# A transformer layer of causal attention and low-rank feed-forward, rewritten: head pairs, one score pass, transposed probabilities, token-major norms

## The chip, the cores and the metric

The kernel runs on the eight cores of one Trainium2 chip. Each core computes one of eight sequences of 2048 tokens with the same program; the cores exchange nothing. The time is device microseconds of the slowest core, from its first to its last instruction, as a median of several runs. A core has TensorE (PE, with the weight load PEld beside it), VectorE (DVE), ScalarE (ACT), GpSimd (POOL) and SyncE (SP, which here only issues transfers). Each engine works through its own list of instructions in order and waits on semaphores that the others raise.

## The reference

```python
# x: (8, 2048, 1024); H = 16 heads of 64
qkv = einsum('btc,oc->bto', x, w_qkv)             # q, k, v: (b, H, t, 64)
attn = einsum('bhqd,bhkd->bhqk', q, k) * 64**-0.5
attn = where(causal, attn, -inf)
a = clip(attn, -100, 100)
e = exp(a - max(a)); p = e / (sum(e) + 1e-6)
p = p + 1e-8; p = p / sum(p)
out = einsum('bhqk,bhkd->bhqd', p, v)             # back to (b, t, 1024)
x = layernorm(x + einsum('btc,oc->bto', out, w_proj))
P = einsum('bsd,dr->bsr', x, U1)                  # 1024 -> 256
Hh = gelu(einsum('bsr,rf->bsf', P, V1) + b1)      # 256 -> 4096
Q = einsum('bsf,fr->bsr', Hh, U2)                 # 4096 -> 256
x = layernorm(x + einsum('bsr,rd->bsd', Q, V2) + b2)
```

## The kernel before

Everything is kept feature-major: a tile has features on the partitions and tokens along its rows. Matmul operands are bf16, sums are f32 in PSUM, which is split in two tensors of four banks, `PS0` and `PS1`. Each engine has a function of its own (`pe`, `dve`, `act`, `pool`, `sp`) with its loops in the order of execution; semaphores with running counts tie them together.

The program has five stages that stand one behind the other:

- *Projections and the first score pass.* `pe` makes q and k of a head pair (line 262), with 64-row strips of scores pumped in between (line 238, a mask added by line 243). DVE reduces each strip to row maxima (lines 507 and 510), and nothing else of these scores is kept. Values follow (line 278), again with strips between. POOL's queue loads x and the weights as bf16.
- *The second score pass.* For one head after the other the scores are made again, transposed: keys on the partitions, queries along the row (line 313). A 65th row of the staged q carries the negative maximum, so that ACT's exponential (line 643) needs no other operand. The result is already the moving operand of the value matmul (line 329), which collects a head's 2048 queries in all four banks of `PS1`; a 65th column of ones gives the row sums. A logarithm and an exponential over one row of 1024 numbers (lines 622 to 627), a two-part split on DVE and three matmuls with one row (lines 339 to 343) spread the factors, and DVE scales (lines 532, 534).
- *Output projection* (line 406), with the residual sum (line 558) and matmuls with a column of ones for the sums of the norm (lines 379, 381).
- *Norm*: rows of 2048 numbers on ACT, spread by matmuls (lines 389, 391), then a subtraction and a multiplication over all of x on DVE (lines 571, 573).
- *Feed-forward* in two blocks of 1024 tokens (lines 429, 444, 455, 468; gelu in line 685), and the second norm like the first, followed by the store of `x_f`.

## Time and profile before

| | |
|---|---|
| time, median of 3 runs | 1689.88 us (1689.07 to 1692.29) |
| profiled execution, slowest core | span 1701.3 us, core 5 |
| the eight cores | 1681.1 to 1701.3 us, mean granted clock 0.73 to 0.74 |
| busy: PE, DVE, ACT, POOL | 1169.8 (69%), 658.4 (39%), 580.1 (34%), 44.6 us (3%) |
| matmuls | 4504 |
| chain that ended last | PE 58%, DVE 15%, ACT 13%, DMA 4% of the span |
| read from and written to HBM | 44.06 and 8.39 MB |

Busy time is the time in which an engine has an instruction in work; matmuls are pipelined, so that a busy PE is not a PE at its peak. The granted clock is the share of TensorE's full clock that the throttle lets through. "Idle before <- releaser" in a row is the time an engine stood still ahead of these instructions, with what ended it. All durations below are of the one profiled execution.

### The profile page before, as it was taken

To read this page: it belongs to the slowest core of one execution; us is meant where nothing else is said; L and a number is where in the kernel's file an instruction comes from. 1 tells how busy PE (TensorE), PEld (TensorE's weight loads), DVE (VectorE), ACT (ScalarE), POOL (GpSimd) and SP (SyncE) were. 2 spreads that over 40 slices of the span, in tenths; PEclk is the share of its full clock that TensorE was granted. 3 is DMA by queue.
4 is the path that set the end of the run, shared out by engine and by line. 5 is a ranking of instruction groups with operands and counts; after the bars stand their busy time and mean duration, and the time that the engine had idled before them with its cause. 6 is when DMAs were issued, how large, how long until landed. Compare 5 with 4: busy or idle time off the path is not lost.

```text
span 1701.3 us, 15682 instructions; the slowest of 8 cores (1681.1 to 1701.3 us)
## 1 busy us (share of the span) xinstructions
PE 1169.8 (69%) x4504; PEld 432.2 (25%) x4504; DVE 658.4 (39%) x1131; ACT 580.1 (34%) x660; POOL 44.6 (3%) x82
## 2 busy tenths in 40 slices
PE   0699998888888566666666666666660872899850
PEld 0233332222222222222222222222220320333310
DVE  0188887777677022222222222222240227011238
ACT  0111110000000455555555555555520132454450
POOL 3000000000000000000000000000020000000000
PEclk9999997776675766666666666666665765899965
DMA  9600000000000200000000000000049200000004
GB/s 141 107 1 1 1 1 1 1 1 1 1 1 1 38 13 13 13 13 13 13 13 13 13 13 13 13 13 13 1 145 180 27 7 0 0 1 0 1 0 197
DMA packets 23501, 44.08 MB, mean 26 GB/s; under 512 B 10368, under 2 KB 15488, under 8 KB 21376
## 3 DMA queue, kind: packets, MB, share of 16 engines
q0 software_dynamic: 20320, 26.22, 9.7%
q1 hardware_dynamic: 3104, 16.87, 2.7%
q8 instruction: 44, 0.72, 0.2%
q14 instruction: 33, 0.27, 0.1%
HBM read 44.06 MB, written 8.39 MB: 31 GB/s over the span
## 4 chain that ended last, share of the span: by engine, by line
PE 58%; DVE 15%; ACT 13%; issue 6%; DMA 4%; another core or an unknown queue 3%; POOL 1%; DVEq 0%; ACTq 0%; POOLq 0%; SPq 0%
PE PS L313 10%; PE PS L238 7%; PE PS L329 7%; PE PS L262 6%; PE PS L278 5%; ACT pt L643 5%; DVE mx_sb L510 5%; PE PS L406 4%; PE PS L444 3%; PE PS L455 3%; DMA wqk_bf<-wqkT 3%; DVE alo_sb L524 2%; PE PS L339 2%; DVE x_f L573 2%
## 5 line engine op out<-in xcount | busy, mean ns | idle before, releaser
L643 ACT ACTIVATE pt<-PS 128x1024 bf16<-128x1024 f32 (+7 forms) x384 | 283.6, 773 | 257.1 <-PE PS L313 171.7
L510 DVE TENSOR_REDUCE mx_sb<-PS 128x1 f32<-128x512 f32 (+3 forms) x576 | 317.9, 617 | 75.3 <-PE PS L238 59.7
L313 PE MATMUL PS<-qs,ks 65*128 65x512 bf16 (+3 forms) x640 | 241.1, 466 | 67.2 <-ACT pt L643 40.9
L238 PE MATMUL PS<-kp,qp 64*128 64x512 bf16 (+3 forms) x640 | 190.9, 400 | 54.2 <-DVE mx_sb L510 47.3
L329 PE MATMUL PS<-pt,vT_all 128*65 128x512 bf16 (+3 forms) x640 | 196.2, 428 | 0.0
L522 DVE CAST abf_sb<-lnw 1x1024 bf16<-1x1024 f32 x32 | 21.8, 681 | 437.2 <-ACT lnw L627 437.2
L262 PE MATMUL PS<-x_bf,wqk_bf 128*128 128x512 bf16 x512 | 124.7, 388 | 54.4 <-DMA wqk_bf<-wqkT 54.4
L339 PE MATMUL PS<-u_bf,vt_sb 1*64 1x512 bf16 x64 | 39.2, 616 | 172.1 <-DVE alo_sb L524 172.1
L313 PEld LDWEIGHTS PS<-qs,ks 65*128 65x128 bf16 x640 | 72.0, 117 | 231.8 <-issue 209.0
L406 PE MATMUL PS<-op,wpot 128*128 128x512 bf16 x256 | 72.0, 446 | 52.5 <-DMA wpot<-wpT 49.8
L278 PE MATMUL PS<-wv_bf,x_bf 128*128 128x512 bf16 x256 | 101.8, 570 | 0.0
L606 ACT ACTIVATE vT_all<-PS 128x1024 bf16<-128x1024 f32 x16 | 16.4, 1026 | 248.8 <-PE PS L278 248.8
L238 PEld LDWEIGHTS PS<-kp,qp 64*128 64x128 bf16 x640 | 47.1, 96 | 181.6 <-issue 169.4
L329 PEld LDWEIGHTS PS<-pt,vT_all 128*65 128x65 bf16 x640 | 79.3, 138 | 52.6 <-issue 31.3
L685 ACT ACTIVATE H_bf<-PS,b_sb 128x1024 bf16<-128x1024 f32 x64 | 71.1, 1113 | 42.1 <-PE PS L444 42.1
L532 DVE COPY ba_sb<-PS 64x512 f32<-64x512 f32 x64 | 44.4, 693 | 96.3 <-PE PS L343 96.1
L655 ACT ACTIVATE sqbf<-x_f 128x1024 bf16<-128x1024 f32 x32 | 32.6, 1053 | 135.3 <-DVE x_f L558 122.0
L585 DVE SCALAR_TENSOR_TENSOR x_f<-PS,b_sb,x_f 128x1024 f32<-128x1024 f32 x16 | 20.0, 1281 | 147.2 <-PE PS L468 146.7
L262 PEld LDWEIGHTS PS<-x_bf,wqk_bf 128*128 128x128 bf16 x512 | 47.4, 99 | 112.6 <-issue 67.4
L444 PE MATMUL PS<-P_bf,V_bf 128*128 128x512 bf16 x256 | 69.0, 396 | 4.5 <-ACT P_bf L678 4.5
L316 PE MATMUL PS<-M_TU,I_bf 128*128 128x128 bf16 x256 | 68.2, 266 | 0.0
L455 PE MATMUL PS<-H_bf,U_bf 128*128 128x512 bf16 x256 | 66.6, 383 | 2.0 <-ACT H_bf L685 2.0
(83 smaller groups left out, 972.2 us busy)
## 6 DMA issues: line engine op xcount, KB each, us to landing
x_f<-xT SPq DMA_DIRECT2D x8, 1024.0 KB, 17.9
out<-x_f SPq DMA_DIRECT2D x8, 1024.0 KB, 3.9
x_bf<-xT POOLq DMA_DIRECT2D x8, 512.0 KB, 26.0
wqk_bf<-wqkT POOLq DMA_DIRECT2D x8, 512.0 KB, 29.0
qs<-qp POOLq DMA_DIRECT2D x16, 256.0 KB, 3.0
ks<-kp POOLq DMA_DIRECT2D x16, 256.0 KB, 3.7
U_bf<-U POOLq DMA_DIRECT2D x5, 512.0 KB, 48.4
V_bf<-V POOLq DMA_DIRECT2D x5, 512.0 KB, 38.7
```

Source lines behind the costliest of these rows:

```text
L238: mm = e.matmul(PS[:, lo:lo + w], q_pairs[p2][prow:prow + 64, 128 * i:128 * i + 128], k_pairs[p2][prow:prow + 64, a:a + w], start=True, st ...
L262: mm = e.matmul(PS[:, 512 * n4:512 * n4 + 512], wqk_bf[:, cc * 2048 + woff:cc * 2048 + woff + 128], x_bf[:, cc * T + 512 * nn:cc * T + 512 ...
L278: mm = e.matmul(PS[:, 512 * hf:512 * hf + 512], x_bf[:, cc * T + 128 * tt:cc * T + 128 * tt + 128], wv_bf[:, cc * 1024 + 512 * hf:cc * 102 ...
L313: mm = e.matmul(PS0[:, lo:lo + w], k_stage[h % 2][:, 128 * j:128 * j + 128], q_stage[h % 4][:, cpos:cpos + w], start=True, stop=True)
L329: mm = e.matmul(PS1[0:65, pos:b], vT_all[:, 1040 * j + 65 * h:1040 * j + 65 * h + 65], pt_buf[j % 4][:, pos - 128 * j:b - 128 * j], start= ...
L339: e.matmul(PS1[0:64, a:a + 512], vt8_sb[0:1, 65 * h:65 * h + 64], u_bf[0:1, a:a + 512], start=False, stop=True, skip_group_check=True)
L406: mm = e.matmul(PS0[:, lo + 512 * n2:lo + 512 * n2 + 512], wp_ot[ot % 2][:, 128 * cc:128 * cc + 128], O_pairs[cc][:, c:c + 512], start=(cc ...
L444: mm = e.matmul(PS1[:, lo + 512 * hf:lo + 512 * hf + 512], V1_bf[rt][:, 128 * ft:128 * ft + 128], P_bf[rt][:, 512 * hf:512 * hf + 512], st ...
L455: mm = e.matmul(PS0[:, c:c + 512], U2_bf[:, f * RK + 128 * rt:f * RK + 128 * rt + 128], H_bf[f % 2][:, 512 * hf:512 * hf + 512], start=(f ...
L510: e.reduce_max(mx_sb[:, 4 * hh + cb:4 * hh + cb + 1], PS[:, lo:lo + w], axis=AX.X).then_inc(s_red, 1)
L643: e.activation(pt[:, c0:c0 + span], PS0[:, lo:lo + span], AF.Exp).then_inc(s_ex, 1)
L685: e.activation(H_bf[ft % 2][:, :], PS1[:, lo:lo + 1024], AF.Gelu_apprx_tanh, bias=b1_sb[:, ft:ft + 1]).then_inc(s_hb, 1)
```

## The change

The kernel is written anew. The heads go in eight pairs. One table, made by `make_plan`, holds a due time for every step of the attention part; each engine walks through that table and takes its own kinds of steps, so that one merged order holds for all. A step is one of: `mm` (two projection matmuls), `ev` (their eviction), `fill` (the scores of one query tile of 128 rows against up to 1024 keys, both heads), `scan`, `exp`, `alpha`, `scale`, `turn`, `av`, `ot`.

A query tile's scores now stand with queries on the partitions, in three PSUM buffers `PSS` of 1024 columns. One DVE instruction clips them, copies them to f32 in SBUF (`S`, two tiles deep) and keeps the row extreme (line 569); q is negated, so the extreme is a minimum. ACT exponentiates out of SBUF and keeps the row sum (line 653). DVE inverts the sum (line 579), POOL multiplies the probabilities in place (line 741, `P`, four tiles deep), and SP issues a transposing transfer that writes them with keys on the partitions (line 833, `PT`, two groups of two tiles deep). PE multiplies them with the values (line 454), for which the value projection is turned in the same way (line 842). The second score pass, the maxima's detour through PSUM, the logarithm and the spread factors are gone. The 1e-8 in the reference becomes one row, `cb`, which is added to the residual.

After the last scan the output projection works on tiles of 128 tokens with 1024 features along the row (line 547, PSUM buffer `PSS[0]`). DVE adds the residual, takes mean and variance with the statistics instructions (lines 596 to 602) and normalizes with two scalars a token (lines 610 to 615); POOL makes the root (line 787). The normalized rows are turned by SP for the feed-forward part, which runs in four blocks of 512 tokens (lines 489, 506, 518, 532) with the other eight projection tiles and the V2 tiles put between its steps by `late_plan`. The output is stored token-major.

The core of the diff:

```diff
+EARLY = 8
+
+
+ORDER = [[0, 1, 2, 3, 4, 5, 6, 7]] + [[0, 7, 1, 6, 2, 5, 3, 4]] * 7
...
+            half = 0.22 + pw / 960
+            key["fill", tau, c] = dve - 1.5 if prev is None else min(prev, dve - 1.0)
+            key["scan", tau, c] = dve
+            prev = dve + half
+            dve += 2 * half
...
+        act = max(act, dve, landed.get(tau - 4, 0.0))
+        key["exp", tau] = act
+        act += 2 * (0.37 + w / 1200)
+        act_end[tau] = act
+        dve += 0.15
+        key["alpha", tau] = act + 0.1
+        pool = max(pool, act + 0.3)
+        key["scale", tau] = pool
+        pool += 2 * (0.2 + w / 1150)
+        turn = max(turn, pool - (0.2 + w / 1150), av_end.get(g - 2, 0.0))
+        key["turn", tau] = turn
...
+    order = [("wp", t) for t in range(8)]
+    fill = {0: [("wp", t) for t in range(8, 12)],
+            1: [("v2", t) for t in range(0, 4)] + [("wp", t) for t in range(12, 16)],
+            2: [("v2", t) for t in range(4, 8)],
+            3: [("v2", t) for t in range(8, 12)]}
+    order += [("u1", 0), ("pb", 0)]
+    for n in range(4):
+        extra = fill[n]
+        gap = 26 // len(extra)
+        for f in range(33):
+            order.append(("ff", n, f))
+            if f >= 2 and (f - 2) % gap == 0 and (f - 2) // gap < len(extra):
+                order.append(extra[(f - 2) // gap])
+            if f == 30 and n < 3:
+                order.append(("u1", n + 1))
+            if f == 31 and n < 3:
+                order.append(("pb", n + 1))
+        order.append(("qe", n))
+    order += [("v2", t) for t in range(12, 16)]
+    return order
...
-                    mm = e.matmul(PS[:, lo:lo + w],
-                                  q_pairs[p2][prow:prow + 64, 128 * i:128 * i + 128],
-                                  k_pairs[p2][prow:prow + 64, a:a + w],
-                                  start=True, stop=True)
...
+        for _, kind, a in plan:
+            if kind == "mm":
...
+                for cc in (2 * part, 2 * part + 1):
+                    mm = e.matmul(PSP[:, :], W[p % 2][:, 384 * cc + woff:384 * cc + woff + 128],
+                                  x_bf[:, 4096 * n + 512 * cc:4096 * n + 512 * cc + 512],
+                                  start=(cc == 0), stop=(cc == NCC - 1))
...
+                if k >= 2:
+                    e.wait_ge(s_dv, k - 1)
+                for b in range(0, w, 512):
+                    bw = min(512, w - b)
+                    for h in range(2):
+                        r = 64 * h
+                        mm = e.matmul(PSS[(k + h) % 3][:, b:b + bw],
+                                      qT[p % 2][r:r + 64, 128 * i:128 * i + 128],
+                                      kT[p % 2][r:r + 64, a0 + b:a0 + b + bw],
+                                      start=True, stop=True)
+                        if b + 512 >= w and a0 + w <= 128 * i:
+                            mm.then_inc(s_fl, 1)
+                if a0 + w > 128 * i:
+                    for half2 in range(2):
+                        for h in range(2):
+                            r = 64 * h
+                            mm = e.matmul(PSS[(k + h) % 3][:, w - 128:w],
+                                          ML[r:r + 64, 128 * half2:128 * half2 + 128],
+                                          MR[r:r + 64, 128 * half2:128 * half2 + 128],
+                                          start=False, stop=True, skip_group_check=True)
+                            if half2 == 1:
+                                mm.then_inc(s_fl, 1)
+            elif kind == "av":
...
-                    mm = e.matmul(PS0[:, lo:lo + w], k_stage[h % 2][:, 128 * j:128 * j + 128],
-                                  q_stage[h % 4][:, cpos:cpos + w], start=True, stop=True)
-                    if cpos == 128 * j:
-                        mm = e.matmul(PS0[:, lo:lo + 128], I_bf[:, :], M_TU[:, :],
-                                      start=False, stop=True, skip_group_check=True)
...
+                    for h in range(2):
+                        mm = e.matmul(PSO[64 * h:64 * h + 64, a0:256],
+                                      V[p % 2][:, 128 * j + 64 * h:128 * j + 64 * h + 64],
+                                      PT[g % 2][h][:, 256 * j + a0:256 * j + 256],
+                                      start=(j == 0), stop=(j == 2 * gg + 1),
+                                      skip_group_check=True)
...
+                    if 32 * n + f >= 2:
+                        e.wait_ge(s_hb, 32 * n + f - 1)
+                    PH = (PSO, PSP)[f % 2]
+                    for rt in range(2):
+                        mm = e.matmul(PH[:, :], V1_bf[rt][:, 128 * f:128 * f + 128],
+                                      P_bf[rt][:, :], start=(rt == 0), stop=(rt == 1))
...
+    def out_tile_wp(e, t):
+        n = out_no["wp", t]
+        if n == 0:
+            e.wait_ge(s_dv, NITEM)
+        else:
+            e.wait_ge(s_ad, n)
+        e.wait_ge(s_ot, 56 + max(ORDER[7].index(b) for b in range(t // 2 + 1)) + 1)
+        for hf in range(2):
+            for p in range(8):
+                mm = e.matmul(PSS[0][:, 512 * hf:512 * hf + 512],
+                              O_T[p][:, 128 * t:128 * t + 128],
+                              wp_bf[:, 1024 * p + 512 * hf:1024 * p + 512 * hf + 512],
+                              start=(p == 0), stop=(p == 7))
...
+                for h in range(2):
+                    k = ITEM0[tau] + 2 * c + h
+                    if c == 0 and tau >= 2:
+                        e.wait_ge(s_ex, 2 * (tau - 2) + h + 1)
+                    e.wait_ge(s_fl, k + 1)
+                    col = 2 * (tau % 4) + h
+                    if c == 1:
+                        e.wait_ge(s_dv, k - 1)
+                    e.tensor_scalar(
+                        S[tau % 2][h][:, a0:a0 + w], PSS[k % 3][:, 0:w], -100.0,
+                        (BIG if c == 0 else macc[:, col:col + 1]), ALU.max, ALU.min,
+                        accum_out=macc[:, col:col + 1]).then_inc(s_dv, 1)
...
+            e.tensor_add(xt[t][:, :], PSS[0][:, :], xt[t][:, :]).then_inc(s_ad, 1)
+            e.wait_ge(s_ad, n + 1)
+            r = 12 * (n % 2)
+            e.bn_stats(bn[:, r:r + 6], xt[t][:, 0:512]).then_inc(s_bs, 1)
+            e.bn_stats(bn[:, r + 6:r + 12], xt[t][:, 512:1024]).then_inc(s_bs, 1)
+            e.wait_ge(s_bs, 2 * n + 2)
+            e.bn_aggr(mv[:, 2 * n:2 * n + 2], bn[:, r:r + 12]).then_inc(s_ag, 1)
...
+                for h in range(2):
+                    last = ITEM0[tau + 1] - 2 + h
+                    col = 2 * (tau % 4) + h
+                    e.wait_ge(s_dv, last + 1)
+                    if tau >= 4:
+                        e.wait_ge(s_al, tau - 3)
+                    e.activation(P[tau % 4][h][:, 0:w], S[tau % 2][h][:, 0:w], AF.Exp,
+                                 scale=-1.0, bias=macc[:, col:col + 1],
+                                 accum_out=ssum[:, col:col + 1]).then_inc(s_ex, 1)
...
-                        e.reduce_max(mx_sb[:, 4 * hh + cb:4 * hh + cb + 1], PS[:, lo:lo + w],
-                                     axis=AX.X).then_inc(s_red, 1)
...
+                for h in range(2):
+                    col = 2 * (tau % 4) + h
+                    e.tensor_scalar(P[tau % 4][h][:, 0:w], P[tau % 4][h][:, 0:w],
+                                    alf[:, col:col + 1], 1.0 / ACONST, ALU.mult,
+                                    ALU.mult).then_inc(s_sl, 1)
...
+            if kind == "turn":
+                tau = a[0]
+                i, g = tile(tau), tau // 2
+                if tau % 2 == 0 and g >= 2:
+                    e.wait_ge(s_av, g - 1)
+                for h in range(2):
+                    e.wait_ge(s_sl, 2 * tau + h + 1)
+                    pt3 = PT[g % 2][h][:, :].rearrange("p (j q) -> p j q", q=256)
+                    e.dma_start_transpose(
+                        out=pt3[:, 0:i + 1, 128 * (tau % 2):128 * (tau % 2) + 128],
+                        in_=P[tau % 4][h][:, 0:128 * (i + 1)]).then_inc(s_tr[tau % 4], 16)
+            elif kind == "vturn":
```

PE in the second score pass before (`qs`, `ks`: staged q and k; `pt`: exponentials):

```order
L313 MATMUL PS<-qs,ks 128x512
L316 MATMUL PS<-M_TU,I_bf 128x128
L313 MATMUL PS<-qs,ks 128x512 x2
L329 MATMUL PS<-pt,vT_all 65x384
L329 MATMUL PS<-pt,vT_all 65x512 x3
```

A query tile's scores and the value product of an earlier key tile take turns there, one head at a time. PE now, in the second head pair (`pss`, `pso`, `psp`: PSUM; `pt_73`, `pt_74`: turned probabilities of the two heads; `w_59`: projection weights):

```order
L422 MATMUL pss<-kt_55,qt_53 128x512 x4
L432 MATMUL pss<-mr,ml 128x128 x4
L400 MATMUL psp<-x_bf,w_59 128x512 x4
L454 MATMUL pso<-pt_73,v_58 64x256
L454 MATMUL pso<-pt_74,v_58 64x256
L454 MATMUL pso<-pt_73,v_58 64x256
L454 MATMUL pso<-pt_74,v_58 64x256
...
L400 MATMUL psp<-x_bf,w_59 128x512 x2
L422 MATMUL pss<-kt_55,qt_53 128x512 x4
```

Scores, projections of the next pair and value matmuls now share one list, in pieces of two to eight matmuls. ACT in the second score pass before:

```order
L643 ACTIVATE pt<-PS 128x1024
L643 ACTIVATE pt<-PS 128x896
L643 ACTIVATE pt<-PS 128x768
L643 ACTIVATE pt<-PS 128x640
L622 ACTIVATE u_bf<-PS 1x1024
L624 ACTIVATE lnw<-PS,cst 1x1024
L627 ACTIVATE lnw<-lnw 1x1024
```

The exponentials came out of PSUM, with the factors of half a head between them. ACT now, in the middle of the attention part (`p`, `s`: buffers of probabilities and scores):

```order
L653 ACTIVATE p_69,ssum<-s_61,macc 128x1152
L653 ACTIVATE p_70,ssum<-s_62,macc 128x1152
L633 ACTIVATE vt,vs<-psp 128x512
L653 ACTIVATE p_71,ssum<-s_63,macc 128x1280
L653 ACTIVATE p_72,ssum<-s_64,macc 128x1280
L659 ACTIVATE ot_47<-pso 128x256
```

The exponentials come out of SBUF, up to 2048 columns wide, and the evictions of the projections stand between them. PE in the feed-forward part before:

```order
L444 MATMUL PS<-P_bf,V_bf 128x512 x8
L455 MATMUL PS<-H_bf,U_bf 128x512 x4
L444 MATMUL PS<-P_bf,V_bf 128x512 x4
L455 MATMUL PS<-H_bf,U_bf 128x512 x4
L444 MATMUL PS<-P_bf,V_bf 128x512 x4
```

And now (`psp`, `pso`: the two gelu buffers; `hb`: gelu results):

```order
L506 MATMUL psp<-pb_127,V1a 128x512
L506 MATMUL psp<-pb_128,V1b 128x512
L518 MATMUL pss<-hb_123,U_bf 128x512 x2
L506 MATMUL pso<-pb_127,V1a 128x512
L506 MATMUL pso<-pb_128,V1b 128x512
L518 MATMUL pss<-hb_124,U_bf 128x512 x2
```

A step has half as many columns as before and two matmuls on each side of the gelu, where there were four.

## Rows read from the trace of the kernel before

**Rows 1.** Busy time in stretches of the span: engines, clock, DMA share, GB/s

```profile
75.00:251.00 176.00, 164.62 (x806) 63.52 (x806) 146.17 (x332) 27.63 (x27) 0.00 (x0) 1.00 0.00 1
252.00:546.00 294.00, 250.75 (x783) 76.30 (x781) 219.07 (x497) 16.58 (x17) 0.00 (x0) 0.68 0.00 1
572.00:1244.00 672.00, 447.32 (x1726) 176.10 (x1725) 143.80 (x186) 380.43 (x484) 14.32 (x28) 0.66 0.05 12
...
1450.00:1615.00 165.00, 151.22 (x639) 62.96 (x638) 18.14 (x15) 81.79 (x74) 0.00 (x0) 0.93 0.00 1
1615.00:1701.00 86.00, 26.31 (x83) 7.04 (x80) 51.12 (x35) 24.65 (x21) 0.00 (x0) 0.59 0.24 98
```

**Rows 2.** Groups of instructions by shape: DVE

```profile
L510 DVE TENSOR_REDUCE mx_sb<-PS 128x1 f32<-128x512 f32 x432 | 268.8, 684 | 68.1 <-PE PS L238 59.7 <-DVE m_all L494 6.1 <-PE PS L243 2.1
...
L510 DVE TENSOR_REDUCE mx_sb<-PS 128x1 f32<-128x128 f32 x48 | 11.7, 282 | 0.9 <-PE PS L243 0.8
...
L494 DVE TENSOR_REDUCE m_all<-mx_sb 128x1 f32<-128x3 f32 x64 | 7.1, 152 | 3.7 <-issue 0.2
...
L558 DVE TENSOR_TENSOR x_f<-x_f,PS 128x1024 f32<-128x1024 f32 x16 | 19.5, 1221 | 98.4 <-PE PS L406 98.4
```

**Rows 3.** The same: ACT

```profile
L655 ACT ACTIVATE sqbf<-x_f 128x1024 bf16<-128x1024 f32 x32 | 32.6, 1053 | 135.3 <-DVE x_f L558 122.0 <-DVE x_f L585 12.4 <-PE PS L381 0.9
...
L673 ACT ACTIVATE op<-x_f 128x2048 bf16<-128x2048 f32 x8 | 15.3, 1910 | 37.8 <-DVE x_f L573 37.8
...
L643 ACT ACTIVATE pt<-PS 128x512 bf16<-128x512 f32 x32 | 19.0, 594 | 0.4
...
L643 ACT ACTIVATE pt<-PS 128x128 bf16<-128x128 f32 x32 | 8.8, 275 | 5.8 <-PE PS L316 5.8
```

**Rows 4.** Instructions in order of time: PE, start and duration in us

```profile
248.28 0.49 PE L238 MATMUL PS<-kp,qp 64*128 64x512 bf16 x3
248.71 0.23 PE L243 MATMUL PS<-M_TL,I_bf 128*128 128x128 bf16 x1
248.87 0.28 PE L238 MATMUL PS<-kp,qp 64*128 64x256 bf16 x1
...
700.05 0.63 PE L339 MATMUL PS<-u_bf,vt_sb 1*64 1x512 bf16 x1
700.05 0.63 PE L341 MATMUL PS<-abf_sb,ones_row 1*64 1x512 bf16 x1
700.48 0.63 PE L343 MATMUL PS<-alo_sb,ones_row 1*64 1x512 bf16 x1
```

**Rows 5.** Groups of instructions by shape: POOL

```profile
L704 POOL TENSOR_SCALAR_AFFINE_SELECT I_f<-I_f 128x128 f32<-128x128 f32 x1 | 0.3, 292 | 0.2 <-POOL I_f L702 0.2
```

**Rows 6.** DMA: issues with KB each and median us to landing; one queue

```profile
qs<-qp POOLq DMA_DIRECT2D x16, 256.0 KB, 3.0
ks<-kp POOLq DMA_DIRECT2D x16, 256.0 KB, 3.7
...
qs<-mt_sb SPq DMA_DIRECT2D x16, 4.0 KB, 1.7
...
out<-x_f SPq DMA_DIRECT2D x8, 1024.0 KB, 3.9
...
q0 software_dynamic: 20320, 26.22, 9.7%
```

**Rows 7.** Instructions in order of time at the start: PE's first matmuls

```profile
15.12 0.59 PE L262 MATMUL PS<-x_bf,wqk_bf 128*128 128x512 bf16 x1 [15.12 <-DMA wqk_bf<-wqkT]
...
21.68 0.58 PE L262 MATMUL PS<-x_bf,wqk_bf 128*128 128x512 bf16 x1 [5.97 <-DMA wqk_bf<-wqkT]
```

**Rows 8.** Chain that ended last, output projection: start, us, what

```profile
1335.91 4.31 PE PS L406 x16
```

**Rows 9.** Instructions in order of time, feed-forward

```profile
1480.61 1.03 PE L444 MATMUL PS<-P_bf,V_bf 128*128 128x512 bf16 x4
...
1481.79 1.11 ACT L685 ACTIVATE H_bf<-PS,b_sb 128x1024 bf16<-128x1024 f32 x1 [0.61 <-PE PS L444]
```

1288 lines of the change are left out of this document (631 added, 657 removed).

## The prediction

> **What bounds the kernel now.** I read the busy time by stage first [rows 1]. No engine is full for long. In the first score pass (75 to 546 us) PE is busy 165 of 176 us and then 251 of 294 us, with DVE close behind. In the second pass (572 to 1244 us) the scores are made a second time: PE is busy 447 of 672 us, ACT 380, at a mean granted clock of 0.66. The feed-forward stage has PE at 151 of 165 us, and the last 86 us hold a norm in which DVE has 51 us and PE 26. The kernel is therefore bound by its stages standing one behind the other and, inside the second pass, by PE and ACT waiting for each other in turn. The second pass alone is 40% of the span. The reader should carry away two numbers: a PE order that is one long stream is busy 92 to 94% of its time (151 of 165, 165 of 176), an order of short answers only 57 to 67%.
>
> **The change, built up anew.** Nearly every instruction is new, so I don't subtract. I price the three parts of the new program: the start up to the end of head pair 0, seven equal head pairs, and what follows the last scan. A pair has 16 query tiles of width 128 to 2048, 17,408 columns a head, 34,816 a pair.
>
> *DVE per pair.* 48 scans out of PSUM. The old reductions give 282 ns at 128 columns and 684 at 512 [rows 2], so 1.05 ns a column and 148 ns fixed: 36.5 + 7.1 = 43.6 us. The running minimum that each scan also writes has no row: nothing, or one more short instruction (152 ns, the reduction over 3 columns), so 0 to 7.3 us; I take half, 3.6. With 16 reciprocals of 0.15 it makes 49.6 us.
>
> *ACT per pair.* 32 exponentials, now out of SBUF. From 1.053 us at 1024 and 1.910 at 2048 columns [rows 3]: 0.837 ns a column, 196 ns fixed, 29.1 + 6.3 = 35.4 us. The row sum they also write costs between nothing and the shortest row of ACT, 275 ns: 0 to 8.8, I take 4.4. Twelve evictions at 0.594 are 7.1, and eight of 256 columns at 0.38 (between the 128 and 512 rows) are 3.0. Sum 49.9 us.
>
> *PE per pair.* A 512 matmul costs 0.237 us (151.22 us for 639, [rows 1]). 96 projections are 22.8. The scores go as two heads on the two 64-row halves. [rows 4] show that such pairs run side by side: three matmuls of 512, 512 and 256 columns start within 0.43 us before the next line, where one after the other they would need 0.59. So 34 pairs of 512 are 8.1, 32 mask pairs 1.9. The last matmul writes two halves of the PSUM partitions; in [rows 4] L339 and L341, which do just that, both start at 700.05, and the third at 700.48. 72 such pairs of 256 columns are 8.5. A change between half and whole array costs about 0.10 us: L243, 128 columns, starts at 248.71 and its successor at 248.87, 0.16 against 0.06. The new order has 520 such changes, 6.5 us a pair. Sum 47.8 us at the full clock.
>
> *POOL per pair.* 32 in-place multiplications. The only rows of the kind are 128 columns in 292 ns [rows 5]. If all of that is fixed, a pair costs 9 us; if it all scales, 2.28 ns a column, 79 us. I take 292 ns plus the 1.05 ns a column of DVE: 46 us. The Trainium skill, GPSIMD Engine Reference, section on performance versus the Vector engine, puts elementwise work there at about 2.6 cycles of 1.2 GHz an element, and its engine selection table says one-input work runs at roughly line rate; by the first the pair would cost 75 us, by the second some 38 (estimates), and no row here decides.
>
> *Transposing transfers per pair.* 34,816 columns of 256 bytes and 0.5 MB of values: 9.4 MB, all on SP's queue. No transpose is in the trace. A plain SBUF copy of 256 KB takes 3.0 or 3.7 us against 1.7 for 4 KB [rows 6], so 1.3 to 2.0 us for the bytes, 202 to 131 GB/s; a store of 1 MB on SP's own queue lands in 3.9 us, 269 GB/s. That is 35 to 72 us; I take 50, nearer the two faster rows because many are in flight at once. The Trainium skill, DMA: Bandwidth & Descriptors, section on latency and other measured facts, gives 261 GB/s for transposes with a strided middle dimension, which would be 36 us (estimate).
>
> So five engines have 46 to 50 us each for a pair, and none is clearly late. What is added is waiting. A probability buffer is one of four. From the start of a 2048-column tile's exponentials to the landing of its transposes: 3.8 (two exponentials) + 0.3 + 2.4 (the first scaling) + 5.5 (both transposes at 190 GB/s) + 1.7 = 13.7 us, while four tiles take 12.5 us at 50 us a pair. The scan also waits for the exponential two tiles back, and behind a waiting transpose on SP the next transposes and the values' stand queued; PE's attention matmuls wait for those. I take 86% for the fullest engine, below the 92 to 94% of a plain stream and well above the 57 to 67% of [rows 1]: 50 / 0.86 = 58 us. Seven pairs: 406 us. Bounds 50 / 0.94 = 53 and 50 / 0.76 = 66.
>
> *Start.* The loads deliver 1 MB of bf16 in 6.5 us: the first x and weight pair is there at 15.1, the second at 21.7 [rows 7]. The new first unit needs 1.83 MB, at 20 us; with eight key matmuls and the evictions the first scan is at 26. The fourth quarter of x is there at 40. From then PE has 24 + 96 projections (28 us) and more than half of the pair's other 25 us: until 83 if nothing of pair 1 ran earlier; DVE alone would end at 45 + 21 = 66. I take 78 (70 to 83).
>
> *After the last scan.* The last exponentials, the reload of x and an addition on POOL put the first residual addition at +9 us. An output tile is 16 matmuls in one PSUM buffer, so each waits for the addition before: 4.31 us [rows 8] + 1.22 [rows 2] + 0.25. The eighth is ready at 9 + 1.5 + 6 x 5.8 + 4.3 = 50, and with 16 matmuls of U1 and two evictions the feed-forward loop starts at +55. A step there is four matmuls, 0.95 us. But the step's matmul must pass through ACT: 0.32 from its ideal end to ACT's start (1480.61 + 0.86 to 1481.79, [rows 9]), 0.68 for 512 columns (1.11 less 512 x 0.837), 0.15 back: 1.15. With two buffers the period is (1.15 + 0.43 + 0.43) / 2 = 1.0 us. 128 steps are 128 us, the matmuls put between 11 + 30 + 11 (U1, eight projection tiles, twelve V2 tiles at 0.237 a matmul). The end: last evictions and matmuls 2.1, four tiles of addition, statistics and norm at 3.6 on DVE, 1.3 for root and last norm, 3.9 for the store [rows 6]: 21 us. In all 55 + 180 + 21 = 256 us; the norms over whole rows of 2048 in the old kernel are gone, and DVE's 32 tiles at about 4 us lie beside PE's 180.
>
> **Sum.** 78 + 406 + 256 = 740 us on the scale of the profiled span of 1701.3; the median of the runs is 1689.9, 0.7% less, so **735 us**.
>
> **The rivals.**
> - *Everything fits.* The plan's order hides the waits, 53 us a pair, the loop after it at 0.92: 78 + 371 + 236 = 685, 680 us. For it: 0.94 in [rows 1]. Against it: the 13.7 us above.
> - *The transposes pace.* 131 GB/s, 72 us a pair, nothing beside it late: 78 + 7 x 75 + 256 = 859, 853 us. For it: all on one queue, in order.
> - *POOL paces.* 2.28 ns a column: 79 us a pair, 78 + 560 + 256 = 894, 888 us; the rule of 2.6 cycles named above leads here.
> - *The clock.* Fills are cut into short pieces between waits. At the second pass's mean clock of 0.66 PE needs 48 / 0.66 = 73 us, at 94% 77: 78 + 539 + 280 = 897, 891 us. Against it: where PE was one stream, the clock stayed at 1.00 (75 to 251 us) and 0.93 (1450 to 1615).
> - *Halves don't run together* on the new operands, so the change's pairing does nothing: PE 47.8 + 18.5 = 66, at 94% 71: 78 + 497 + 256 = 831, 825 us.
> - *Slower than before.* The transposes move in 256-byte pieces at the price of a packet on POOL's queue: 9.7% of 16 x 1701 us for 20,320 packets [rows 6] is 0.13 us each. 75.5 MB are 295,000 pieces; on 16 engines 2,400 us, and with start and end some 2,700 us. It decides from 1,360 us of transposes on, 74 ns a piece: then the total passes 1690. Against it: the 256 KB copies of 2 x 1.3 us already move faster.
>
> **How the numbers follow.** Chances: the forecast 0.50, everything fits 0.20, transposes 0.10, clock 0.07, POOL 0.06, halves 0.05, slower 0.02. The forecast's own bounds are 78 + 371 + 245 = 694 to 83 + 462 + 270 = 815. The range of 655 to 860 takes in most of the first rival, the transposes' and the halves'; the clock and POOL cases, half of the first rival's lower tail and the slow one lie outside, about 0.2. A change within 0.2% (about 3.4 us, what a measurement can tell) would need a pair of 195 us, which no case gives: 0.01. Faster 0.97, slower 0.02.
>
> **What would show it.** In the new profile: scans of 1.22 to 1.37 us at 1024 columns, exponentials of 1.05 to 1.33 at 1024, scalings of about 1.4, a transpose of 2048 columns landing within 5 us; DVE, ACT and PE each above 80% busy between 80 and 480 us, with a period of 58 us; clock near 1.00 there. A feed-forward step of 1.0 us, and 256 us from the last scan to the end. The forecast is wrong if one engine is above 95% and the others far below (one of the pacing rivals), if all of them are below 75% (waits in the four-buffer ring cost more than I gave them), or if PE's clock rests at its lower level in the attention stage.

## The result, and the profile after

The changed kernel takes **973.39 us** (median of 5 runs, 968.41 to 990.17), against 1690.43 for the kernel before on the same chip: a ratio of **0.574** (0.573 to 0.576). The direction was right. The time is 238 us above the forecast and outside the range of 655 to 860. Two of the five runs fell in a slower state, with a lower granted clock on the cores of one die; the ratio and all times of kernels below are of runs outside that state, where the median here is 970.75 us. The profiled execution has a span of 971.8 us on core 4.

On the axis of the forecast's sum, the parts came out so. A head pair begins with its first scan; the times are the starts of these scans in the trace.

| part | predicted | measured | difference |
|---|---|---|---|
| up to the first scan of pair 1 | 78 | 120.9 | +43 |
| pairs 1 to 6 | 6 x 58 = 348 | 120.9 to 599.0: 6 x 79.7 = 478 | +130 |
| pair 7, up to the end of the last scan | 58 | 102.8 | +45 |
| after the last scan | 256 | 270.0 | +14 |

The busy time in stretches shows where it lies. They are pair 0, pairs 1 to 6, pair 7, then the first output tiles, the feed-forward loop and the end, the counterpart of [rows 1]. The columns are the same: length, then PE, PEld, DVE, ACT and POOL with their instructions, PE's granted clock, the DMA engines' share, GB/s.

```profile
29.60:121.00 91.40, 65.12 (x389) 24.24 (x396) 44.06 (x112) 49.83 (x97) 30.53 (x30) 0.89 0.67 115
121.00:599.00 478.00, 311.20 (x2274) 118.31 (x2318) 264.36 (x673) 292.13 (x529) 230.28 (x203) 0.88 0.74 128
599.00:702.00 103.00, 38.21 (x289) 18.69 (x286) 48.95 (x121) 41.84 (x74) 46.03 (x45) 0.58 0.99 154
702.00:760.00 58.00, 39.87 (x203) 18.50 (x208) 26.43 (x39) 5.04 (x9) 31.00 (x24) 0.91 0.65 157
760.00:950.00 190.00, 170.94 (x720) 64.37 (x733) 87.13 (x117) 94.84 (x142) 86.45 (x71) 0.97 0.23 66
950.00:972.00 22.00, 7.27 (x16) 1.70 (x16) 14.25 (x21) 0.81 (x2) 4.58 (x8) 0.53 0.30 120
```

In pairs 1 to 6 no engine is near full: PE 65% (311 of 478), ACT 61%, DVE 55%, POOL 48%, the DMA engines 74%. Of the engines that the forecast had priced this is the case named at its end: all below 75%, waits. One list stands outside these columns, and it is the fullest: SP, which issues the transposes. Its issues, added up from the trace over the same six pairs, take 60.2 us a pair, 76%. One of them takes 1.13 us at least and 1.44 at the median. The first two lines below are nearly all that SP waited for in pairs 1 to 6 (total us, times, longest), the third is of the whole execution (shortest, median and longest issue in ns):

```profile
SPq L829 <- PE pso L454: 51.4, 18, 5.1
SPq L831 <- POOL p L741: 41.7, 20, 6.0
L833 SPq DMA_TRANSPOSE pt<-p x256: 1128/1442/12928, 32.1 to 722.7; - x128
```

The computing instructions cost about what was forecast, or less. Groups by shape, the counterparts of [rows 2, 3, 5]:

```profile
L569 DVE TENSOR_SCALAR_CACHE_REDUCE s<-pss 128x1024 f32<-128x1024 f32 x144 | 170.5, 1221 | 99.3 <-PE pss L422 71.2 <-ACT p L653 15.7 <-PE pss L432 12.4
L569 DVE DVE_READ_ACCUMULATOR s<-pss 128x1 f32 x256 | 21.2, 83 | 0.0
L653 ACT ACTIVATE p<-s,macc 128x1024 bf16<-128x1024 f32 x16 | 18.1, 1137 | 0.0
L653 ACT ACTIVATE p<-s,macc 128x2048 bf16<-128x2048 f32 x16 | 31.8, 1992 | 0.1
L653 ACT ACTIVATION_READ_ACCUMULATOR p<-s,macc 128x1 f32 x256 | 48.4, 189 | 0.0
L741 POOL TENSOR_SCALAR p<-p,alf 128x1024 bf16<-128x1024 bf16 x16 | 17.7, 1117 | 2.8 <-DVE alf L579 2.8
L741 POOL TENSOR_SCALAR p<-p,alf 128x2048 bf16<-128x2048 bf16 x16 | 31.4, 1974 | 33.7 <-DVE alf L579 33.7
```

A scan of 1024 columns is 1.22 us, an exponential 1.14, both inside the margins given, the scan at the lower edge; the scaling is 1.12 us, below the 1.4 forecast. The row minimum and the row sum come out through an instruction of their own, 83 and 189 ns, where I had allowed 0 to 152 and 0 to 275. By the busy columns a pair costs DVE 44.1 us (264.4 / 6; forecast 49.6), ACT 48.7 (49.9), POOL 38.4 (46) and PE 51.9 at a mean clock of 0.88 (47.8 at the full clock).

What the engines waited for in pairs 1 to 6 (total us, times, longest):

```profile
POOL p L741 <- DVE alf L579: 257.9, 67, 15.6
DVE s L569 <- PE pss L432: 110.7, 59, 10.8
ACT p L653 <- DMA pt<-p: 53.6, 9, 9.9
DVE s L569 <- PE pss L422: 52.9, 40, 5.2
PE pso L454 <- DMA pt<-p: 47.2, 8, 11.4
PE psp L400 <- ACT kt L639: 35.9, 24, 10.5
PE psp L400 <- ACT qt L639: 29.6, 17, 3.8
```

DVE waits for scores, so PE is late; but PE is idle a third of the time, and waits for ACT's evictions of q and k and for turned probabilities. How that comes about can be seen in one stretch of 10 us, the instructions in order of time:

```profile
308.45 1.99 ACT L653 ACTIVATE p<-s,macc 128x2048 bf16<-128x2048 f32 x1
308.93 0.60 PE L400 MATMUL psp<-x_bf,w 128*128 128x512 bf16 x2
310.44 1.99 ACT L653 ACTIVATE p<-s,macc 128x2048 bf16<-128x2048 f32 x1
312.43 0.58 ACT L639 ACTIVATE qt<-psp 128x512 bf16<-128x512 f32 x1
313.15 1.01 PE L400 MATMUL psp<-x_bf,w 128*128 128x512 bf16 x2 [3.62 <-ACT qt L639]
314.10 0.61 PE L422 MATMUL pss<-kt,qt 64*128 64x512 bf16 x2
315.04 0.69 DVE L569 TENSOR_SCALAR_CACHE_REDUCE s<-pss 128x512 f32<-128x512 f32 x1 [4.88 <-PE pss L432]
316.26 0.16 DVE L579 RECIPROCAL alf<-ssum 128x2 f32<-128x2 f32 x1
316.59 3.92 POOL L741 TENSOR_SCALAR p<-p,alf 128x2048 bf16<-128x2048 bf16 x2 [6.16 <-DVE alf L579]
```

At 309.5 PE has ended a projection unit. There is one projection buffer (`PSP`), and its eviction stands in ACT's list behind two exponentials of 2 us. PE waits 3.62 us, and the next score fill stands behind the waiting projection in PE's list. So DVE waits 4.88 us for that fill. Behind the waiting scan stands the reciprocal of a tile whose exponentials ended at 312.4; it runs at 316.26, and POOL gets that tile 4 us late, and with it SP, whose transpose follows the scaling. One short wait in PE's list has gone through DVE's and POOL's.

A second pattern comes once a pair. The next weights are issued on POOL's queue (L707, at 283.48 and five other places), and in pairs 1 to 5 a transpose issued within 2 us of them lands late. In pair 0 one lands late while the last of x and the next weights are loading, and in pair 7 issues stand still beside the loads for the later stages, on a larger scale. From the chains of waits (start, us, what) in pair 0, in pairs 1 to 6 and in pair 7:

```profile
36.13 8.53 DMA pt<-p
...
125.10 12.13 DMA pt<-p
205.23 9.15 DMA pt<-p
284.86 9.31 DMA pt<-p
364.21 9.62 DMA pt<-p
445.83 9.77 DMA pt<-p
...
603.34 12.93 SPq L833
616.38 8.91 SPq L833
```

The median landing of a transpose is 3.9 us. In pair 7 the DMA share is 0.99, and single issues on SP take 13 and 9 us.

### The profile page after: what moved, and what is told of

Same layout as the page of the kernel before. It is cut to its first block, busy times and chain, and to the rows that moved or that the text cites. A ratio compares the mean times of both kernels' runs of the same rounds, so it can differ in the third digit from the quotient of the medians.

```text
span 971.8 us, 14474 instructions; the slowest of 8 cores (954.2 to 971.8 us)
## 1 busy us (share of the span) xinstructions
PE 642.0 (66%) x3915; PEld 248.6 (26%) x3984; DVE 485.4 (50%) x1083; ACT 487.3 (50%) x852; POOL 436.6 (45%) x398
## 4 chain that ended last, share of the span: by engine, by line
PE 43%; SPq 15%; DMA 12%; issue 11%; ACT 10%; DVE 4%; POOL 4%; ACTq 0%; DVEq 0%; POOLq 0%
PE psp L400 13%; SPq L833 13%; DMA pt<-p 9%; PE pss L518 6%; PE pss L547 6%; ACT p L653 5%; PE pso L454 5%; PE pss L422 4%; POOL p L741 3%; PE psp L506 3%; PE pso L506 3%; DVE s L569 2%; SPq L842 2%; PE pss L532 2%; DMA x_bf<-xh 2%
## 5 line engine op out<-in xcount | busy, mean ns | idle before, releaser
L741 POOL TENSOR_SCALAR p<-p,alf 128x128 bf16<-128x128 bf16 (+15 forms) x256 | 296.1, 1172 | 387.4 <-DVE alf L579 387.2
L653 ACT ACTIVATE p<-s,macc 128x128 bf16<-128x128 f32 (+15 forms) x256 | 304.8, 1193 | 135.5 <-DMA pt<-p 90.1
L569 DVE TENSOR_SCALAR_CACHE_REDUCE s<-pss 128x1024 f32<-128x1024 f32 (+7 forms) x256 | 244.0, 989 | 220.1 <-PE pss L432 124.1
L400 PE MATMUL psp<-x_bf,w 128*128 128x512 bf16 x719 | 225.3, 424 | 120.8 <-ACT kt L639 39.0
L454 PE MATMUL pso<-pt,v 128*64 128x256 bf16 (+1 forms) x1152 | 100.3, 305 | 105.6 <-DMA pt<-p 99.3
L422 PE MATMUL pss<-kt,qt 64*128 64x512 bf16 (+3 forms) x640 | 105.7, 394 | 51.6 <-DVE s L569 50.6
L569 DVE TENSOR_SCALAR_CACHE_REDUCE s<-pss,macc 128x256 f32<-128x256 f32 (+7 forms) x128 | 99.4, 814 | 63.2 <-PE pss L432 63.0
L454 PEld LDWEIGHTS pso<-pt,v 128*64 128x64 bf16 x1152 | 61.8, 122 | 157.2 <-issue 152.7
L518 PE MATMUL pss<-hb,U_bf 128*128 128x512 bf16 x250 | 75.5, 381 | 12.6 <-ACT hb L694 6.7
L547 PE MATMUL pss<-wp_bf,ot 128*128 128x512 bf16 x251 | 61.3, 398 | 17.0 <-DVE xt L596 15.6
L579 DVE RECIPROCAL alf<-ssum 128x2 f32<-128x2 f32 x128 | 19.1, 159 | 63.2 <-ACT p L653 57.0
L547 PEld LDWEIGHTS pss<-wp_bf,ot 128*128 128x128 bf16 x256 | 25.2, 101 | 51.9 <-issue 26.7
```

The lines of the kernel that those rows point to most:

```text
L400: mm = e.matmul(PSP[:, :], W[p % 2][:, 384 * cc + woff:384 * cc + woff + 128], x_bf[:, 4096 * n + 512 * cc:4096 * n + 512 * cc + 512], sta ...
L422: mm = e.matmul(PSS[(k + h) % 3][:, b:b + bw], qT[p % 2][r:r + 64, 128 * i:128 * i + 128], kT[p % 2][r:r + 64, a0 + b:a0 + b + bw], start= ...
L454: mm = e.matmul(PSO[64 * h:64 * h + 64, a0:256], V[p % 2][:, 128 * j + 64 * h:128 * j + 64 * h + 64], PT[g % 2][h][:, 256 * j + a0:256 * j ...
L518: mm = e.matmul(PSS[1][:, 512 * rt:512 * rt + 512], U2_bf[:, 256 * ff + 128 * rt:256 * ff + 128 * rt + 128], H_bf[ff % 4][:, :], start=(ff ...
L547: mm = e.matmul(PSS[0][:, 512 * hf:512 * hf + 512], O_T[p][:, 128 * t:128 * t + 128], wp_bf[:, 1024 * p + 512 * hf:1024 * p + 512 * hf + 512],
L569: e.tensor_scalar(S[tau % 2][h][:, a0:a0 + w], PSS[k % 3][:, 0:w], -100.0, (BIG if c == 0 else macc[:, col:col + 1]), ALU.max, ALU.min, ac ...
```

## The experiments

Theory 1: the loop projection, eviction, next projection holds the lists up. Theory 2: loads collide with the transposes. Theory 3: the transposes' own time in the ring paces. The first column is the median of the runs of each kernel (of e3 and e4 one run), the others are from the slowest core of the one profiled; "pair" is the mean of pairs 1 to 6.

| kernel | us | pair 0 | pair | pair 7 | after the last scan |
|---|---|---|---|---|---|
| as changed | 970.8 | 91.3 | 79.7 | 102.8 | 270.0 |
| e1 no projection loop | 912.0 | 80.9 | 71.7 | 100.1 | 268.2 |
| e2 no weight loads | 941.6 | 86.6 | 74.3 | 101.4 | 275.5 |
| e3 short transposes | 913.4 | 86.8 | 76.0 | 73.0 | 265.2 |
| e4 = e1 + e2 | 889.5 | 79.5 | 66.9 | 102.6 | 275.1 |
| e12 = e1 + e2 + e3 | 825.1 | 80.3 | 61.4 | 78.3 | 266.8 |
| e5 tight units | 933.6 | 87.0 | 74.3 | 98.1 | 270.0 |
| e6 late loads moved | 957.8 | 90.9 | 78.9 | 79.2 | 283.3 |
| e7 = e5 + e6 + loads in pieces | 915.7 | 92.6 | 71.2 | 74.8 | 291.7 |
| e8 = e7 replanned | 872.0 | 79.4 | 67.0 | 74.4 | 289.9 |
| e9 = e8, short transposes | 794.4 | 78.4 | 58.2 | 63.2 | 275.2 |
| e10 = e8, tail moved | 875.7 | 77.7 | 66.7 | 72.0 | 296.3 |
| e11 = e10, other margins | 878.8 | 77.9 | 67.4 | 74.7 | 296.1 |

**e1, the projection loop cut.** Two places of the edit:

```diff
-                if part == 0 and m >= 1:
+                if part == 0 and 1 <= m <= 12:
                     e.wait_ge(s_ev, m)
...
-                    e.activation(vT[:, 512 * n:512 * n + 512], PSP[:, :], AF.Copy,
+                    e.activation(vT[:, 512 * n:512 * n + 512], src, AF.Copy,
```

> From pair 1 on TensorE writes its projections without waiting for ScalarE's evictions; ScalarE still makes twelve evictions a pair, from a fixed row in SBUF and into buffers that nobody reads, and the scores, values of pairs 1 to 6 are those of pair 0, those of pair 7 are zero. Every instruction stays where it stood in its engine's list; only the loop projection, eviction, next projection is cut. If the single projection buffer holds the lists up (theory 1), a pair falls from 80 to about 71 us and the whole to some 900 us. If the collision of weight loads and transposes does it (theory 2), or the transposes' own time in the four-deep ring (theory 3), a pair stays within 2 us of 80 and the whole within 955 to 975.

A pair fell by 8.0 us, the whole to 912: theory 1 has the largest share. The edit cuts the loop in both directions, PE's waits for evictions and ACT's for projections, and also the waits of a pair's first scores and values for them; those last two do not stand among the waits of the kernel as changed, so I put the 8.0 us down to the loop. It is not all. Once PE runs free, the transposes come to the front; these waits for them were 53.6 and 47.2 us before:

```profile
ACT p L654 <- DMA pt<-p: 69.9, 24, 9.6
PE pso L454 <- DMA pt<-p: 68.2, 24, 8.6
```

**e2, weights loaded for two pairs only.**

```diff
...
             elif kind == "wload":
-                p = a[0]
-                if p < 8:
-                    e.wait_ge(s_mm, 12 * (p - 1))
-                    wload(e, p)
+                pass
```

> The weight loads of pairs 2 to 7 are left out: even pairs compute with the weights of pair 0, odd ones with those of pair 1. Nothing else is changed; the loads after the last projection stay. Theory 2 (the loads share the DMA engines with the transposes once a pair): the transposes of 9 to 12 us fall to some 3 to 5, a pair from 80 to 71 to 74 us, the whole to 925 to 940. Theories 1 and 3: a pair stays at 78 to 80, the whole above 960.

A pair fell by 5.4 us, to 74.3, just above what theory 2 named, and the longest landing left in the chain of pairs 1 to 6 is 5.00 us. Theory 2 holds, for 5 of the 22 us that a pair is too long.

**e3, transposes of one block.**

```diff
...
-                        out=pt3[:, 0:i + 1, 128 * (tau % 2):128 * (tau % 2) + 128],
-                        in_=P[tau % 4][h][:, 0:128 * (i + 1)]).then_inc(s_tr[tau % 4], 16)
+                        out=pt3[:, 0:1, 128 * (tau % 2):128 * (tau % 2) + 128],
+                        in_=P[tau % 4][h][:, 0:128]).then_inc(s_tr[tau % 4], 16)
```

> Each transposing transfer of probabilities turns only the first 128 columns; the rest of the turned buffer is zero, so only the values of the first keys count. There are as many transfers, each with SyncE's shortest time (1.2 us) and landing in 2.3 us. Theory 3 (transposes and their ring pace the pair): 60 to 65 us a pair, 830 to 870 in all, and the last pair loses most. Theory 1: 76 to 79 us a pair, 945 to 965 in all, the last pair excepted. Theory 2 expects something between, since the collisions go with the transposes' bytes: 72 us a pair.

A pair fell by only 3.7 us, as theory 1 had it, although the transposes of probabilities lost 88% of their bytes. Their number stays: SP still needs 43.2 us a pair to issue them, against 60.2, so the run takes out the bytes and about a quarter of SP's time, not the issues. Pair 7 fell by 30 us, to 73.0: its length came from the transposes meeting the late loads. The run also gives the price of the transposes. SP's queue (packets, MB, share of 16 engines), as changed and here:

```profile
q1 hardware_dynamic: 324256, 88.79, 50.0%
```

```profile
q1 hardware_dynamic: 78496, 25.88, 13.6%
```

62.91 MB less took 486 - 124 = 362 us off the DMA engines' time, 5.75 us a MB or 174 GB/s, with what the collisions add to it. The 9.4 MB of a pair are 54 us; I had taken 50.

**e4, e1 and e2 together.** The edits are those above.

> The edits of the first two together: no handshake of projections and evictions from pair 1 on, no weight loads for pairs 2 to 7. If the two causes add, a pair comes to 63 to 65 us and the whole to some 860. If they are one and the same waiting seen twice, the pair is no shorter than in the better of the two alone. If a third cause holds it, it stays above 70.

66.9 us a pair: 12.8 less, against 8.0 + 5.4 apart. The two causes add, to within 0.6 us. The whole stayed at 889.5, above the 860: a pair is 2 to 4 us longer than I had named, and pair 7 keeps its 102.6 us, which I had not put into that number.

**e12, all three left out.** The edits of e1, e2 and e3.

> The kernel as changed, its plan untouched, with the three leave-outs together: no handshake of projections and evictions from pair 1 on (scores and values of pair 0), no weight loads for pairs 2 to 7, one block of 128 columns in each transposing transfer. If these three are all there is beside the engines' own time, a pair comes to the predicted 58 us or less. If the plan's due times and TensorE's granted clock cost something besides, it stays at 62 to 65 us; if the transfers were no cause of their own, at 66 to 67 as without them.

61.4 us a pair, 18.3 below the kernel as changed; the three alone gave 17.1. So beside them some 3 us remain between this and the forecast's 58; the plan's due times and the clock were expected to hold these. The 36 issues of a pair, 43.8 us of SP's time, are still there as well.

**e5, the same loop eased in the plan**, with nothing left out.

```diff
-                    key["mm", p, what, n, a] = at + a * step
-                key["ev", p, what, n] = at + 3 * step + 1.0
+                    key["mm", p, what, n, a] = at + a * min(step, 0.5)
+                key["ev", p, what, n] = at + 3 * min(step, 0.5) + 1.0
                 if what == "v":
-                    key["vturn", p, n] = at + 3 * step + 2.0
+                    key["vturn", p, n] = at + 3 * min(step, 0.5) + 2.0
```

> One number of the plan changed, nothing left out: the four steps of a projection unit are due 0.5 us apart instead of a twelfth of the unit's share of the pair (about 1.1 us), and the eviction and the values' transfer behind them are due earlier by the same. So between the last matmul of a unit and the first of the next there are about 3 us of other work on TensorE, in which the eviction can leave ScalarE's list. Theory 1: a pair from 80 to 71 to 75 us, the whole 915 to 945. Theories 2 and 3: no change, 965 to 980. A rival against it: eight matmuls in a lump hold up the scores that the scans wait for, and the whole gets slower than 980.

A pair fell by 5.4 us and the whole by 37 (ratio 0.553, 0.551 to 0.556): one number of the plan gives two thirds of what cutting the loop gave. A unit's matmuls in a lump cost less than the wait for the eviction.

**e6, the late loads moved.**

```diff
-    for q in range(7):
-        key["wlate", q] = last + 1.0 + 0.8 * q
-    for q in range(7, 13):
-        key["wlate", q] = last + 24.0 + 0.8 * (q - 7)
+    for q in range(4):
+        key["wlate", q] = last + 1.0 + 0.8 * q
+    for q in range(4, 13):
+        key["wlate", q] = pool + 0.01 * q
```

> Nothing left out: of the thirteen loads for the output projection and the feed-forward part only the first four (the projection's weights) stay in the last head pair; the other nine are issued after the last scaling. If the last pair is 22 us longer than the others because these loads share the DMA engines with its transposes, it falls from 102 to 82 to 90 us; the stretch after the last scan grows by the loads that the feed-forward part now waits for, 0 to 15 us; the whole 955 to 970. If the last pair is long for another reason (no projections keep TensorE busy, so its clock falls), it stays above 98, and the whole is 975 to 990.

Pair 7 fell by 23.6 us, and the stretch after it grew by 13.3; the whole gained 13 (ratio 0.567, 0.566 to 0.569). More than half is given back: the loads now meet the last transposes, whose issues on SP take 9 and 17 us.

```profile
678.56 8.95 SPq L833
687.60 16.62 SPq L833
```

**e7, both, and the pair's weights in eight pieces.** The third edit:

```diff
-                key["wload", p + 1] = t0[p - 1] + (begin[3] + 2.0 if p == 1 else 1.0)
+            w0 = t0[p - 1] + (begin[3] + 2.0 if p == 1 else 1.0)
+            for k in range(8):
+                key["wload", p + 1, k] = w0 + k * (t0[p] - 4.0 - w0) / 8
...
```

> The two edits before together, and each pair's weights loaded in eight pieces spread over the pair before they are needed, in place of two in a burst. If the three causes are separate, 9 of the 80 us of a pair go with the first, up to 6 with the pieces, and the last pair loses some 15: 68 to 70 us a pair, 870 to 900 in all. If spreading the loads only spreads the same collision, a pair stays at 72 to 75 and the whole at 900 to 930.

915.7 us, in the second case's range; the pair of 71.2 lies between the two cases. It is 3.1 us below e5, where leaving the loads out had given 5.4: spreading avoids the burst, but the bytes stay.

**e8, the plan's other margins set anew.** Some twenty numbers of `make_plan`; the edits that say most:

```diff
-        act += 2 * (0.37 + w / 1200)
+        act += 2 * (0.59 + w / 1889.42)
...
-        landed[tau] = turn + 2.0
+        landed[tau] = turn + 3.12
...
-            key["ot", g] = at + 0.5
+            key["ot", g] = at + 1.41
```

> As the one before, and the plan's other costs and margins set anew after the durations seen in the trace (exponentials, scalings, landings longer than planned, scores due earlier, outputs later). If wrong due times still cost waits when the projection loop and the collisions are eased, a pair comes to 62 to 66 us and the whole to 830 to 870. If what is left is the transfers' own time and TensorE's granted clock, it is within 1.5% of the kernel before this one, in either direction.

**871.95 us**, ratio 0.517 (0.514 to 0.520), with nothing left out: 10% below the kernel as changed, the best of those that compute everything. A pair is 67.0 us, just above what I expected. Its stretches, the pairs 1 to 6, then from the last scan to the feed-forward loop:

```profile
105.78:507.85 402.07, 297.71 (x2312) 125.32 (x2312) 264.32 (x674) 287.86 (x528) 245.47 (x232) 0.93 0.91 151
582.20:670.00 87.80, 53.42 (x228) 22.28 (x229) 34.01 (x50) 8.27 (x13) 49.80 (x41) 0.77 1.06 193
```

The fullest resources are now the DMA engines, with a share of 0.91 in the pairs, and SP, whose issues take 58.5 us of a pair, 87%, and which waits only 32 us in all six pairs. Which of the two holds the pair no run tells: e9 shortens both. The same bytes in fewer, longer transposes would tell, and were not tried.

**e9, e8 with the short transposes of e3.**

> The replanned kernel, with each transposing transfer of probabilities cut to its first 128 columns (the rest of the turned buffer is zero, so only the first keys' values count). If the transfers' bytes are what is left once the lists are in step, a pair falls from 67 to 62 to 64 us, more than the 4 us that the same cut took from the kernel as changed, and the last pair to about 60; the whole to some 825 to 840. If what is left is the lists and TensorE's clock, a pair stays at 66 to 67.

58.2 us a pair, below the 62 to 64 expected. The cut takes 8.8 us where it took 3.7 from the kernel as changed: with the lists out of step most of the transposes' time was hidden under other waits. SP's issues fall with it, from 58.5 to 43.8 us a pair. Pairs 1 to 6 of e9, and for comparison of e12:

```profile
105.89:454.88 348.99, 280.16 (x2312) 120.72 (x2312) 262.61 (x674) 287.45 (x532) 246.07 (x232) 0.98 0.25 40
```

```profile
109.38:477.55 368.17, 287.50 (x2274) 118.08 (x2318) 264.44 (x674) 289.65 (x528) 224.25 (x192) 0.95 0.13 27
```

ACT is at 82% in the first, 79% in the second. e9 keeps the projection loop and the weight loads that e12 leaves out, and is still faster: the 3 us left over in e12 belong to the order of the lists, or to the clock (0.98 against 0.95); the two were not separated.

**e10, three moves behind the last scan of e8.**

```diff
-        key["wp", t] = dve + 0.1 + 0.01 * t
+        key["wp", t] = max(dve, av_end[NG - 1]) + 1.0 + 0.01 * t
...
                 elif part == 4:
+                    for r in range(4):
+                        e.wait_ge(s_tr[r], 32 * (NPT // 4))
...
```

> The replanned kernel with three moves behind its last scans, nothing left out: the nine late loads wait until the last transposes have landed, the last four of them until the first four residual additions on GpSimd, and TensorE takes the last value products before the first output tiles (so that the residual's second half, whose loads stand behind the last output copy in ScalarE's list, starts some 50 us earlier). If the backlog of SyncE's transfers (10 and 19 us for one issue) and that late residual set the end, the stretch behind the last scan falls from 290 to 265 to 275 us, the whole to 845 to 860. If the loads are then late for the feed-forward loop by as much, 868 to 880.

It gained nothing: 875.7, ratio 0.516 (0.513 to 0.519), as in the second case named, and the stretch behind the last scan grew from 289.9 to 296.3. Its chain after the last scan shows the backlog on SP at two places, the last transposes of probabilities (L835) and now the first of norm rows (L859, 11.38 us):

```profile
585.66 10.87 SPq L835
630.52 11.38 SPq L859
646.09 12.86 DMA yt<-yb
```

The residual's 8 MB, the nine loads and the transposes need the DMA engines at the same time: the packets' time in e8 adds up to 1.06 of the stretch. Moving some of them only moved the collision here.

**e11, a second set of margins** for e10's plan.

> As the one before, with a second set of the plan's costs and margins, found with the durations of single instructions and one shared rate for the transposing transfers (0.18 us for each 128 columns). If the order of the lists still costs something, a pair comes to 64 to 65.5 us and the whole 8 to 20 us below the one before. If the order's share is used up, the two are within 1%.

67.4 us a pair and 878.8 in all, within 1%: this second set of margins gained nothing.

## Why the prediction was wrong, point by point

**The prices of computing instructions: right.** Scans, exponentials and the row sums lie within the bounds, scalings below. The two row halves run side by side on the new operands: the four score matmuls of 512 columns below take 0.61 us, where one after the other they would need 0.95 at the 0.237 of the forecast, and the two of a pair start within 0.01 us of each other.

```profile
318.43 0.61 PE L422 MATMUL pss<-kt,qt 64*128 64x512 bf16 x4
```

PE, with every pair of heads counted as one, needs 46.7 us a pair at a clock of 0.98 (280.2 / 6 in e9), against 47.8. Transposes cost 54 us of DMA time against 50. The Trainium skill, DMA: Bandwidth & Descriptors, section on latency and other measured facts, has 261 GB/s for transposes with a strided middle dimension, which would be 36 us a pair (an estimate from that page); the 174 GB/s measured in e3 do not agree, and decide.

**The failing step: "I take 86% for the fullest engine": 50 / 0.86 = 58 us a pair.** A pair takes 79.7 us, and both numbers of the quotient failed. The 50: the fullest list is none of the five that I put at 46 to 50 us. SP needs 60.2 us a pair to issue the transposes, a term that my sum had at nothing, and still 56.2 with the weight loads left out (e2); either is near 58 or above it before any wait. With 60.2 in place of 50 the same quotient gives 70 us (an estimate). The 86%: SP is busy 76%. I had drawn the share from rows of engines with one stream or with short answers [rows 1], and looked for the loss in the four-deep ring. The runs show three things in its place. First, the plan's order: the loop through the single projection buffer costs 8.0 us, and a wait in it spreads to other lists (e1, e5). Second, loads in bursts: 5.4 us (e2); my sum for a pair had no weight loads at all beside the transposes. Third, the transposes' bytes: 3.7 us as the order stands, 8.8 when it is in step (e3, e9).

Each step gives some of it back: 79.7, tight units 74.3, loads moved and in pieces 71.2, other margins 67.0, short transposes 58.2. That the last equals the forecast is luck: the forecast held this with all transposes, and with them and the weight loads no run came below 66.7 (e10). What it supports are the sums of PE, DVE, ACT and POOL, with ACT the fullest in e9 at 82%. Part of the 60.2 us may be SP standing still before busy DMA engines; 43.2 of it stay with the short transposes of e3.

**Pair 7, mis-sized by 45 us.** I gave it the time of any other pair. It has no projections, but thirteen loads of 512 KB for the later stages, which I had not placed. The transposes' collision with them is shown by e3 (73.0 us) and e6 (79.2): with the bytes of the transposes or nine of the loads taken out of the pair, 30 and 24 us come back, and the rest of the 45 it has in common with the other pairs.

**The start, mis-sized by 43 us.** The first scan came at 29.6 us, not 26. For the rest I gave pair 0 52 us. It holds two pairs' projections, and PE alone is busy 65.1 us in it, 59.6 of 78.4 in e9. The seventh of 24 projection units begins at 50.7 us, when I had counted 72 of 192 matmuls as done by 40. The leave-outs take 10 us off (e1), 5 (e2) and 5 (e3), the new margins 12 (e8); the other 80 us hold PE's work and the waits between, and no run took these apart.

**After the last scan: 270 against 256**, the term with the least error. The feed-forward step came out as forecast. V2 tiles put in after every six steps start 6.89 us apart, and one takes 0.86, so a step is 1.005 us, forecast 1.0:

```profile
875.06 0.86 PE pss L532 x4
881.95 0.86 PE pss L532 x4
```

The loop starts 58 us after the last scan (55) and lasts 190 (180), the end takes 22.5 (21).

**The rivals.** POOL did not pace: 2048 columns in 1.974 us and 1024 in 1.117 are 0.84 ns a column, below the 1.05 that I had taken from DVE. The Trainium skill, GPSIMD Engine Reference, engine selection, expects roughly line rate for one-input work, and this trace agrees. The 2.6 cycles an element that the Trainium skill has in the same page's section on performance versus the Vector engine would be some 4.4 us for 2048 columns (an estimate from that page); the 1.974 us do not fit, and the section itself calls the 2.6 cycles the price of two inputs, which my rival had overlooked. Transposes pace: not in the kernel as changed (e3), but nearly so in e8, where the DMA engines have 61 of the 67 us of a pair (0.91 x 67.0) and SP's issues 58.5. The clock: 0.88 in pairs 1 to 6 where I expected about 1.00, not the 0.66 of the rival. In these rows it is lower where PE waits more: 0.88 at 65% busy, 0.98 at 80% in e9, 0.58 in pair 7 at 37%. PE's own work is 51.9 us a pair at 0.88 and 46.7 at 0.98. What the clock costs a pair was not tried, since no edit holds it fixed.

**The range** was too narrow upward: all rivals changed the price of one resource, and none joined the waits of several lists that are each about two thirds full. The 130 us of pairs 1 to 6 alone lead to 865, just over it; the start and pair 7, for which the rivals all kept the forecast's value or a pair's, add 88.

## What to carry to other kernels

When several engines walk one merged order and all have nearly as much work, the waits between them can set the time, and not the fullest engine alone; look for short loops through a single buffer whose release stands behind a long instruction in another engine's list, and give that release a place of its own. Count the DMA engines as one more engine, with all loads in its sum, and the queue that issues the transfers as another, with the number of its transfers times the time of one issue, and place loads for later stages where no stream of transposes runs. A resource that gains little when it is cut may only be hidden behind waits: cut it again once they are gone.

## What was unexpected in the hardware

- A transposing transfer has a floor. With one block of 128 columns each, they still land in 2.4 us at the median (3.9 as changed), and take SP about 1.1 to 1.2 us to issue (300.21, e3). 36 of them are 43 us of a pair, however short:

```profile
300.21 1.09 SPq L836 DMA_TRANSPOSE pt<-p  x1
```

- An issue on SP is not always short: where loads fill the DMA engines, one takes 9 to 17 us (603.34 in the kernel as changed, 687.60 in e6), and everything behind it on that queue waits.
- A row sum or row minimum kept by a wide instruction costs a second instruction, 189 ns on ACT and 83 on DVE; on ACT that is 6 us of a pair's 49.
